# A fixed order of work per batch in the first stage of a mixing and expert kernel

### What does this kernel compute?

```python
B, T, C = 4, 512, 512
def mix(r, k, v, w, u, time_emb):                     # layer 0: r = x, k = v = fside
    tf = sigmoid(sum(time_emb, -1))
    decay = exp(-exp(w)) * (0.5 + 0.5 * tf)
    ek = exp(minimum(k, 30)); ekv = ek * v
    nf, df = scan(a = a * decay + ekv), scan(a = a * decay + ek)        # forward in time
    nb, db = the same two scans in reverse
    euk = exp(minimum(u + k, 30))
    return sigmoid(r) * (nf + nb - ekv + euk * v) / maximum(df + db - ek + euk, 1e-8) * (0.8 + 0.2 * tf)

def layer0_ffn(t):                                    # t: 2048 tokens x 512
    scores = softmax(t @ gate_w.T); weights, indices = top_k(scores, 2)     # 16 experts, F = 352
    y = sum over the chosen experts of weight * ((silu(t @ w1.T) * (t @ w3.T)) @ w2.T)
    z = (silu(t @ sw1.T) * (t @ sw3.T)) @ sw2.T       # shared experts, SF = 704
    return y + z

x = x + layer0_ffn(mix(x, fside, fside, L0 w, u, cond))
x = x + layer1_ffn(mix(x, fside, fside, L1 w, u, cond))   # ternary weights: scale = 1 / mean(abs(w))
```

### What does the change do?

The same instructions are done in another order in the first stage, and three buffers or issuers change:

- The first unit's loads, clips and exponentials move into the decay stage, and with them the mixing buffers and its functions are made earlier. `mix_dve` is cut into `mix_scans` and `mix_rest`.
- The loop over batch and channel block becomes a written-out pattern per batch. TensorE places each down tile of the batch before between up tiles or halves of up tiles of this batch. VectorE does unit 4b+4 ahead of hidden tile 0 of batch b, and the other hidden tiles one at a time between units.
- The odd down tiles of the last batch go to banks of `ps_u`.
- `th` no longer shares its place with `y_sb`.
- From the third on, ScalarE issues the loads of the raw weights itself, each after the sum that frees the buffer. SyncE issued them before.
- The counting matmuls stand behind the last batch's first up tile and one down tile; hidden tile 0 of the last batch comes between `choose` and `place_rows`; the scatters are shared out otherwise among the low halves.

```diff
             @block.sync        # decay stage
             def _(sp):
+                sp.dma_start(wu_sb[:], wu).then_inc(s["small_in"], 16)
                 sp.dma_start(cond_sb[:], cond).then_inc(s["small_in"], 16)
-                sp.dma_start(wu_sb[:], wu).then_inc(s["small_in"], 16)
+                load_k(sp, 0)
+                load(sp, 0)
...
                 act.activation(tf[:], ps_c[:, 0:B], ACT.Exp, scale=-1.0).then_inc(s["exp_s"], 1)
+                prep_exp(act, 0)
...
             def _(dve):
+                dve.wait_ge(s["small_in"], 32)
+                prep_dve(dve, 0)
                 dve.wait_ge(s["exp_s"], 1)
...
-            th = at("th", [P, 2, T], F32, Y)
+            th = at("th", [P, 2, T], F32, W + 36864)
...
+            def y_bank(b, t):
+                return ps_u[:, 0, t // 2] if b == B - 1 and t % 2 else ps_y[:]
...
             # ScalarE, batch b + 1's units beside batch b's tiles
+                def sums(b, c, half):
+                    for m in (4 * c + 2 * half, 4 * c + 2 * half + 1) if b == 0 else ():
+                        sum_abs(m)
+                        if m + 2 < NW:
+                            act.wait_ge(s["abs_summed"], m + 1)
+                            act.dma_start(raw[:, m % 2], wp[m + 2]).then_inc(s[f"raw_in{m % 2}"], 16)
...
+                for b in range(B - 1):
+                    u = CK * (b + 1)
+                    if b:
+                        tanh(b - 1, 5)
+                    x_hi(b, 3)
+                    tokens(b, 3)
+                    if b:
+                        h_hi(b - 1, 5)
+                    prep_act(act, u + 1)
+                    if b == 0:
+                        pieces_hi(CK - 1)
+                    tanh(b, 0)
+                    if b:
+                        evict(b - 1, 0)
+                    x_hi(b + 1, 0)
+                    if b:
+                        evict(b - 1, 1)
+                    prep_act(act, u + 2)
+                    sums(b, 0, 0)
+                    if b:
+                        evict(b - 1, 2)
+                        evict(b - 1, 3)
+                    sums(b, 0, 1)
+                    h_hi(b, 0)
+                    x_hi(b + 1, 1)
+                    tanh(b, 1)
+                    if b + 1 == 2:
+                        act.wait_ge(s["abs_summed"], NW)
+                    tokens(b + 1, 0)
+                    prep_act(act, u + 3)
+                    sums(b, 1, 0)
+                    h_hi(b, 1)
+                    tanh(b, 2)
+                    sums(b, 1, 1)
+                    sums(b, 2, 0)
+                    x_hi(b + 1, 2)
...
             # VectorE
+                for b in range(B - 1):
+                    u = CK * (b + 1)
+                    if b:
+                        hidden(b - 1, 5)
+                    prep_dve(dve, u + 1)
+                    mix_scans(dve, u)
+                    logits(b)
+                    mix_rest(dve, u)
+                    hidden(b, 0)
+                    prep_dve(dve, u + 2)
+                    mix_scans(dve, u + 1)
+                    mix_rest(dve, u + 1)
+                    prep_dve(dve, u + 3)
+                    mix_scans(dve, u + 2)
+                    hidden(b, 1)
+                    mix_rest(dve, u + 2)
+                    hidden(b, 2)
+                    if b < B - 2:
+                        prep_dve(dve, u + 4)
+                    mix_scans(dve, u + 3)
+                    hidden(b, 3)
+                    mix_rest(dve, u + 3)
+                    hidden(b, 4)
...
             # TensorE
                 def down(b, t):
                     y = TT * b + t
-                    wait(pe, s["y_evicted"], y)
+                    wait(pe, s["y_evicted"], y - 1 if b == B - 1 and t else y)
...
-                for b in range(B + 1):
-                    for c in range(CK):
-                        if b < B:
-                            turn(b, c)
-                        if b == 1 and c == 0:
-                            pe.wait_ge(s["piece_lo"], len(pieces))
-                        for f in tiles_of(b, c):
-                            up(b - 1, f)
-                        if b and c == CK - 1:
-                            for t in range(TT):
-                                down(b - 1, t)
-                                if b == B - 1 and t == 1:
-                                    count()
+                for c in range(CK):
+                    turn(0, c)
+                pe.wait_ge(s["piece_lo"], len(pieces))
+                for b in range(B):
+                    up(b, 0)
+                    if b:
+                        down(b - 1, 0)
+                    if b == B - 1:
+                        count()
+                    up_half(b, 1, 0)
+                    if b:
+                        down(b - 1, 1)
+                    up_half(b, 1, 1)
+                    if b:
+                        down(b - 1, 2)
+                    if b < B - 1:
+                        turn(b + 1, 0)
+                    up_half(b, 2, 0)
+                    if b:
+                        down(b - 1, 3)
+                    up_half(b, 2, 1)
+                    up(b, 3)
+                    if b < B - 1:
+                        turn(b + 1, 1)
+                    up(b, 4)
+                    if b < B - 1:
+                        turn(b + 1, 2)
+                    up(b, 5)
+                    if b < B - 1:
+                        turn(b + 1, 3)
+                for t in range(TT):
+                    down(B - 1, t)
```

More of the change, by code:

```diff
@@ new lines, in build @@
+        sm = Sems("m")
+        wkv_bufs, _ = place(W, [
+            ("k_in", [P, 2, T], F32), ("x_in", [P, 2, T], F32),
+            ("ev", [P, 2, 2, T], F32),
+            ("uv", [P, 2, 2, T], F32),
+            ("fw", [P, 2, T], F32),
+            ("bw", [P, 2, T], F32),
+            ("mixed", [P, 2, T], F32)])
+        held_over = ExitStack()
+        ps_d = held_over.enter_context(nc.psum_tensor("ps_d", [P, B * CK], F32))
+        load, load_k, prep_dve, prep_exp, prep_x, prep_act, prep_pool, mix_scans, mix_rest = wkv(sm, wkv_bufs, ps_d)
@@ L274, in build @@
         tok = at("tok", [P, NT, C], F32, D)
         with ExitStack() as st:
[L276 to L284, removed]
@@ L285, in build @@
-            load, load_k, prep_dve, prep_act, prep_pool, mix_dve = wkv(s, bufs, ps_d)
-            mixed = bufs[-1]
+            s = sm
+            mixed = wkv_bufs[-1]
             (s13h, s13l, s2h, s2l), _ = place(A, [
@@ L352, in _, with y_out @@
                 sp.wait_ge(s["zero"], 1)
[L353 to L374, removed]
+                def y_out(b, t):
+                    y = TT * b + t
+                    sp.wait_ge(s["y_evicted"], y + 1)
+                    sp.dma_start(yshared[y], y_sb[:, t % 2]).then_inc(s[f"y_out{t % 2}"], 16)
@@ new lines, in _ @@
+                for u in range(5, NUNIT):
+                    if u >= 2 * CK and u % CK == 2:
+                        y_out(u // CK - 2, 0)
+                    load(sp, u)
+                    if u == 5:
+                        sp.wait_ge(s["piece_lo"], len(pieces))
+                        for m in range(2):
+                            sp.dma_start(raw[:, m % 2], wp[m]).then_inc(s[f"raw_in{m % 2}"], 16)
+                    n = min(CLEAR, NBLK - CLEAR * (u - 5))
+                    if n > 0:
+                        sp.dma_start(xslots.rearrange("(n p) c -> p n c", p=P)[:, CLEAR * (u - 5):CLEAR * (u - 5) + n],
+                                     zero[:].unsqueeze(1).to_broadcast([P, n, C])).then_inc(s["cleared"], 16)
+                    b, c = divmod(u, CK)
+                    if b >= 2 and c == 2:
+                        for t in range(1, TT):
+                            y_out(b - 2, t)
@@ L375, in _ @@
+                for b in range(B - 2, B):
                     for t in range(TT):
-                        y = TT * (b - 1) + t
-                        sp.wait_ge(s["y_evicted"], y + 1)
-                        sp.dma_start(yshared[y], y_sb[:, t % 2]).then_inc(s[f"y_out{t % 2}"], 16)
+                        y_out(b, t)
             @block.gpsimd
@@ L414, in scatter, with pieces_lo @@
                             tok[:, t], None).then_inc(s["scattered"], 16)
-                pool.memset(zero[:], 0.0).then_inc(s["zero"], 1)
+                def pieces_lo(c):
+                    for n in range(cut[c], cut[c + 1]):
+                        _, hi, lo, rows, cols = pieces[n]
+                        pool.wait_ge(s["piece_hi"], n + 1)
+                        pool.tensor_tensor(lo, stage[0:rows, n % 4, 0:cols], f32(hi), ALU.subtract).then_inc(s["piece_lo"], 1)
                 prep_pool(pool, 0)
@@ L418, in _ @@
                 prep_pool(pool, 1)
-                for b in range(B + 1):
-                    for c in range(CK):
-                        if b < B:
[L422 to L430, removed]
-                            pool.wait_ge(s["cleared"], 16 * -(-NBLK // CLEAR))
```

(131 more changed lines are left out.)

221 lines of the change are left out of this document (94 added, 127 removed).

### What does the profiler show before the change?

The page is one execution under the profiler, slowest core; times in us unless marked ns, Lnnn a source line. Parts: engine busy times, 40 slices in busy tenths (PEclk is TensorE's granted clock), DMA queues, the critical chain, the costliest instruction groups (busy, mean ns, idle before and its releaser), DMA issues. The chain is left out here.

```text
span 1116.2 us, 15668 instructions
## 1 busy us (share of the span) xinstructions
PE 797.3 (71%) x3931; PEld 608.9 (55%) x3949; DVE 914.1 (82%) x979; ACT 523.1 (47%) x858; POOL 445.3 (40%) x352
## 2 busy tenths in 40 slices
PE   1018759778999569968967967988823677777764
PEld 1017538557676459857856856878712333333332
DVE  7999994996851199988979988999916999999885
ACT  3335443313211344454344434553304888888874
POOL 3863313403347561447065065452044444552210
PEclk9999879889999779988978988999956788898998
DMA  3326652320034754565454553663156344441111
GB/s 119 99 80 226 246 207 86 132 75 10 20 123 163 267 162 140 167 213 158 156 164 141 199 166 122 223 204 115 40 200 178 75 98 102 104 93 40 38 38 38
DMA packets 66218, 145.82 MB, mean 131 GB/s; under 512 B 7731, under 2 KB 7731, under 8 KB 65907
## 3 DMA queue, kind: packets, MB, share of 16 engines
q1 hardware_dynamic: 56438, 120.02, 32.2%
q0 software_dynamic: 9728, 25.17, 8.9%
HBM read 103.75 MB, written 41.42 MB: 130 GB/s over the span
## 5 line engine op out<-in xcount | busy, mean ns | idle before, releaser
L868 POOL TENSOR_TENSOR wul<-rawu,wuh 128x704 f32 (+1 forms) x64 | 111.9, 1778 | 168.8 <-ACT wuh L909 168.8
L1102 PE MATMUL ps<-wuh,ah 128*128 x376 | 135.5, 360 | 41.6 <-POOL wul L868 37.0
L1102 PE MATMUL ps<-wul,ah 128*128 x376 | 128.6, 342 | 0.0
L1102 PE MATMUL ps<-wuh,al 128*128 x376 | 128.4, 341 | 0.0
L1432 PE MATMUL ps_i<-wq,xqT 128*128 128x512 bf16 x254 | 80.3, 487 | 36.3 <-DVE pre L1379 34.8
L1102 PEld LDWEIGHTS ps<-wuh,ah 128*128 128x128 f32 x376 | 77.1, 205 | 50.7 <-issue 50.5
L934 ACT ACTIVATE gatev<-ps 128x352 f32<-128x352 f32 x47 | 21.8, 464 | 158.7 <-DVE piece L1029 87.5
L872 POOL TENSOR_TENSOR wdl<-rawd,wdh 128x512 f32 (+3 forms) x48 | 66.6, 1414 | 44.9 <-ACT wdh L915 44.9
L662 PE MATMUL ps_u<-xh,s13h 128*128 128x512 f32 (+1 forms) x192 | 79.3, 413 | 0.0
L662 PE MATMUL ps_u<-xl,s13h 128*128 128x512 f32 (+1 forms) x192 | 77.8, 405 | 0.0
L1102 PEld LDWEIGHTS ps<-wul,ah 128*128 128x128 f32 x376 | 77.8, 207 | 0.0
(11 more groups left out here) (222 smaller groups left out, 2397.6 us busy)
## 6 DMA issues: line engine op xcount, KB each, us to landing
rawu<-w SPq DMA_DIRECT2D x64, 352.0 KB, 3.5
rows_in<-xslots SPq DMA_DIRECT2D x47, 256.0 KB, 2.9
yslots<-y_sb SPq DMA_DIRECT2D x47, 256.0 KB, 2.5
xslots<-zero SPq DMA_DIRECT2D x9, 1280.0 KB, 7.7
k_in<-kT SPq DMA_DIRECT2D x32, 256.0 KB, 2.9
raw<-wp SPq DMA_DIRECT2D x16, 512.0 KB, 4.8
rawd<-w SPq DMA_DIRECT2D x32, 256.0 KB, 2.9
piece<-wp SPq DMA_DIRECT2D x16, 512.0 KB, 3.8
```

The source lines that it names most:

```text
L868: pool.tensor_tensor(buffer(wul, n, j), rawu[:, j], f32(buffer(wuh, n, j)), ALU.subtract).then_inc(s["pool_lo"], 1)
L1102: last = pe.matmul(ps[:, p, 0:F], l_[:, p, c], r_, start=(c == 0 and k == 0), stop=(c == CK - 1 and k == 2))
```

### How long did it take before?

| | before |
|---|---|
| time, median of 3 runs | 1117.34 us |
| the profiled execution's own time | 1117.92 us |
| its span | 1116.2 us |
| VectorE (DVE) busy | 914.1 us (82%) |
| TensorE (PE) busy | 797.3 us (71%) |
| ScalarE (ACT) busy | 523.1 us (47%) |
| GpSimd (POOL) busy | 445.3 us (40%) |
| last eviction of the first stage begins | 370.14 us |
| DMA moved | 145.82 MB, mean 131 GB/s |

### Did it help?

Change in run time: -0.99%.

| | before | after |
|---|---|---|
| time, median | 1117.44 us (4 runs, 1117.11 to 1119.65) | 1107.42 us (4 runs, 1104.67 to 1108.43) |
| ratio, 95% interval | | 0.9901 (0.9884 to 0.9919) |
| the profiled execution's own time | 1117.92 us | 1107.81 us |
| its span | 1116.2 us | 1106.1 us |
| last unit of batch 0 mixed (start of the instruction) | 71.95 us | 70.70 us |

The kernel is 10 us faster, a quarter of the 40 us that were summed up at most and a third of the 30 us that were forecast. Of it, 9.0 us (370.14 - 361.17) are there when the first stage ends. The landmarks cut that stage into three: the start and batch 0 gave 1.25 us, batches 1 to 3 gave 13.7 us (290.79 - 71.95 = 218.84 against 275.83 - 70.70 = 205.13), and the part after the last unit took 6.0 us back.

A forecast was written before the change was run, and what follows sets the result against it. VectorE's scans were taken to set the first stage's pace, with each batch's matmuls having to fit beside them. Gains of 31 + 4 + 5 = 40 us at most, less 10 us coming back, gave 1087 us, range 1075 to 1104.

The forecast's parts named there:

- The step that named the mechanism: First stage: work between down tiles, and a whole unit of scans before the first hidden tile, should nearly remove both waits.
- the main term: Between 85 and 295 us: VectorE's six tanh waits and TensorE's eviction waits, the same time, nearly go; counted once, 31 us.
- everything that comes back: Losses, together 10 us: TensorE's clock costs two batches 3 to 4 us each; ScalarE's raw-weight waits a few in batch 1.
- The term behind the last unit: After the last unit: two banks remove part of some 9 us of eviction waits; 5 us gained, as scatters run nearly as long.
- The term of the start: Start: loading the first unit in the decay stage takes out most of two load waits, 3 to 4 us gained.

### Why was the prediction wrong?

The kernel took 1107.42 us after 1117.44 us. The forecast was 1087 us, and the range of 1075 to 1104 us did not hold the time. The direction was right. Two costs make most of the 20 us between: VectorE waited 7.26 us for a tanh that stood on ScalarE behind sums waiting for raw weights, and GpSimd's scatters stood ahead of low halves that TensorE needed behind the last unit. Without both the kernel took 1093.12 us.

**The main cause of the gain.** From the last unit of batch 0 to the last of batch 3 the changed kernel took 13.7 us less, because VectorE's waits for a tanh fell from 30.5 to 14.9 us. Before, VectorE stood 12.7 and 7.8 us for the tanh of the first up tile of batches 1 and 2, behind the four down tiles of the batch before; after, it didn't wait for it at all. In the new order this hangs on TensorE doing that up tile ahead of the down tiles. With the down tiles put back ahead of it in those two batches, VectorE waited 15.8 and 13.2 us and the kernel took 1125.33 us: the gain of 10 us turned into a loss of 8 us. Up to 6.5 us of these two waits stem from a wait of TensorE for a low half, so not all of it is the order itself.

That does not show that the up tile was the only way to this gain. In the kernel before, VectorE's wait of 12.7 us followed on 12.0 us in which TensorE stood for evictions, and the one of 7.8 us on 9.2 us. ScalarE came late to these evictions: to the longest, of 10.65 us, because raw sums and their loads stood ahead of it. By an estimate from these numbers, earlier evictions alone could have taken most of the two waits away in the old order. That was not run.

**The step that named the mechanism failed in part.** The prediction gave the gain to the work put between one down tile and the next, which hides the evictions through one bank, and to a whole unit of scans ahead of the first hidden tile. That the old waits of VectorE and TensorE go together fits the record. The interleaving is worth nothing that shows: with the down tiles of two batches in one block behind the first up tile the kernel took 1101.53 us, 6 us less, and the last unit was mixed no later (1.8 us earlier). TensorE's eviction waits were 4.1 us there, in place of 21.3 us in the old order: they are short once ScalarE comes to the evictions at once, whether or not other tiles stand between them. And VectorE had two units ahead of the first hidden tile in the kernel before, one in the new one; the timeline before has it (two mixed units, at 152.66 and 165.54 us, and then the wait that ends at 178.97 us). That part of the new order asks for the tile earlier, and not later.

**The size of the main term failed.** The tanh waits of 31 us "should nearly go". Half of them went, 15.6 us, and VectorE's own instructions took 2 us more between the two landmarks (187.0 us busy after 184.9 us), which leaves the 13.7 us. Nor did all of the 31 us stand behind down tiles, as the prediction had it: 20.5 us did, and 8.1 us were two waits for the tanh of the next up tile. What stayed, beside one wait of 2.46 us that was 1.95 us before:

- One wait of 7.26 us came from ScalarE standing in line for the raw weights. The prediction priced this at a few microseconds, within 10 us for everything that comes back. With the raw loads from the third on left out, this wait was 1.18 us, the last unit was mixed 6.9 us earlier, and the kernel took 1098.48 us. That it is ScalarE which issues the loads has no share that shows: with SyncE issuing them the kernel took 1108.57 us. The sums stand close together in the new pattern, and they waited 14.7 us for loads in place of 5.9 us.
- Two waits of 2.01 us and one of 1.18 us. The prediction counted 3 to 4 us in each of two batches, because TensorE would need 63 us for a batch and VectorE 60. The waits of 2.01 and 1.18 us in a batch come near that size, but the reason held in part only. Busy were TensorE 61 and 60 us and VectorE 64 and 63 us in these two batches. With a third of the up matmuls left out the waits of 2.01 us were gone, and the one of 1.18 us was not. With the down tiles in a block, and so the evictions earlier on ScalarE, they were 0.23 and 0.59 us at the same work for TensorE. So ScalarE's order has a share in them.

**The term behind the last unit had the wrong sign.** It was counted as a gain of 5 us, on the reckoning that GpSimd's scatters "run nearly as long" as TensorE. But what counted was not GpSimd's total, it was which scatters stood ahead of which low half. GpSimd did 6 scatters, stood idle for 10 us, and then had 15 scatters between the six low halves for which TensorE waits, and 11 behind them. TensorE stood 4.0 us, the granted clock after it was 0.67 for 10 us, and this part took 85.3 us in place of 79.4 us: a loss of 6 us. With 14 scatters in place of 6 ahead of the first low half the wait was 0.7 us, the clock 1.00, this part 78.7 us and the time 1100.32 us. The second bank for the odd down tiles did take the 3.4 us of eviction waits away.

**The term of the start was three times too big.** 3.8 us were won at the first scan, of the 3 to 4 us counted, but 1.35 us at the end of the first unit. The clips of the second unit (0.7 us) had been done before the first scan while VectorE had to wait anyway, and now stand in its way. And while GpSimd does its two products for the second unit, VectorE's sum over 1024 elements took 2.10 us, after 1.23 us before, and the product behind it 1.63 us, after 0.69 us: 0.7 + 0.9 + 0.9 us of the 3.8 us. The Trainium skill, page "GPSIMD Engine Reference", section "1. Specifications", says that GpSimd shares its SBUF interfaces with VectorE, and that VectorE instructions with two SBUF inputs meet contention; the trace agrees, with these four numbers.

**The sum as it should have been:** 1 us at the start, 14 us in the batches, 6 us lost behind the last unit, and 1 us in later stages make 10 us. Against the forecast of 30 us, 11 us were missed behind the last unit (a loss of 6 and not a gain of 5), 7 us in the batches (14 in place of 31 less the 10 that were to come back) and 3 us at the start; the later stages gave 1 us that was not counted. With the raw loads from the third on left out and with the scatters moved, both at once, the kernel took 1093.12 us, which is 24 of the 30 us forecast. So these two costs, 14 us together, are most of the distance to the forecast. That the rest is the term of the start and the tanh waits left over (9.7 us in that kernel) is only argued.

### What carries over to other kernels?

When an engine waits for a result, ask first what stands ahead of it in the producer's queue: in the new order here one tile ahead of four was worth the whole gain, and the finer interleaving behind it nothing that shows. Then ask the same of the engine that frees its buffers: in the old order TensorE stood 10.65 us for one eviction that was itself behind four sums. Let an engine that runs in order wait for a load only where nothing urgent stands behind it. Where one engine does two kinds of work in a stage, look at what stands ahead of each result that another engine waits for, and not only at the total, since idle time early in the stage (10 us on GpSimd here) came back as a wait of TensorE.

### What did the runs show of the hardware?

- The granted clock fell after TensorE had stood idle, and not because it was busy: 0.67 from 340 to 350 us after waits of 1.21 and 2.75 us, where matmuls of 512 columns had been 0.23 us apart and then were mostly 0.43 us apart, the two levels of 2.4 and 1.2 GHz; and 1.00 in the same window, with TensorE busy for all of it, when these waits were 0.7 us in all. So taking 3.3 us of waiting away gave back 6.6 us. The wait of 10.65 us in the kernel before was followed by the same: matmuls 0.43 us apart at first and 0.23 us later. Waits as short as 0.7 us were not followed by it there: with five eviction waits of at most 0.7 us each behind its last unit, the granted clock was 1.00 for all of that part. The Trainium skill, page "TensorE: Matmul & The Clock Gate", section "Part 1: The HAM clock gate", says that activity keeps the full clock and idleness brings half of it. By that rule a denser TensorE keeps its clock, and the trace agrees for this part. The prediction had reckoned the batches at the old clock of 0.87; from the last unit of batch 1 to that of batch 2 it was 0.86, and from there to that of batch 3 0.92 (0.87 and 0.89 in the kernel before).
- A scatter took GpSimd 0.96 us and was followed by 0.30 us in which it did nothing. The 32 of them are 31.2 us of busy time but some 40 us of the engine, and with the six low halves of 1.3 us some 48 us, out of the 61.5 us from the first scatter (299.64 us) to the last eviction (361.17 us).
